# Last part of the shared experts: one pipeline over all pairs of token tiles

**Profiler page.** How to read it: one execution, slowest core, us unless ns; L and a number is a source line. 1 busy time by engine, 2 the same in 40 slices (tenths; PEclk the granted TensorE clock), 3 DMA queues, 4 the chain that set the end, 5 groups by cost and what they waited for, 6 DMA issues and landing times. The chain is left out here.

```text
span 9884.8 us, 111035 instructions
## 1 busy us (share of the span) xinstructions
PE 7301.2 (74%) x31008; PEld 4187.3 (42%) x31008; DVE 6513.3 (66%) x20184; ACT 2558.3 (26%) x3956; POOL 435.3 (4%) x321
## 2 busy tenths in 40 slices
PE   6999999978988999445606656656665579798596
PEld 1333333237954666333303333333333345565464
DVE  6777777731033666555499999999999558644201
ACT  3555555531011333111101111111111123222121
POOL 0000000000000000000000000000000034200202
PEclk8999999987565999667655665655565789998698
DMA  2222222211300000000000000000000000001123
GB/s 58 27 27 27 27 29 28 30 38 51 128 0 27 0 0 0 14 0 0 6 0 1 2 2 0 2 2 0 2 2 0 21 29 29 9 0 46 56 82 94
DMA packets 154035, 221.07 MB, mean 22 GB/s; under 512 B 41653, under 2 KB 108268, under 8 KB 151542
## 3 DMA queue, kind: packets, MB, share of 16 engines
q1 hardware_dynamic: 147574, 200.16, 8.7%
q0 software_dynamic: 6144, 16.79, 0.6%
HBM read 131.27 MB, written 34.47 MB: 17 GB/s over the span
## 5 line engine op out<-in xcount | busy, mean ns | idle before, releaser
L365 DVE TENSOR_REDUCE la_mx_half<-la_pM 128x1 f32<-128x512 f32 x2048 | 1329.2, 687 | 350.4 <-PE la_pM L568 345.8
L461 ACT ACTIVATE la_pt<-la_pS 128x1024 f32<-128x1024 f32 x1024 | 1024.2, 1025 | 799.4 <-PE la_pS L602 799.1
L568 PE MATMUL la_pM<-la_kS,la_qS 96*128 96x512 bf16 x2048 | 718.8, 390 | 39.8 <-DVE la_mx_half L365 19.9
L602 PE MATMUL la_pS<-la_qS,la_kS 99*128 99x512 bf16 x2048 | 612.0, 380 | 0.7
L616 PE MATMUL la_pO<-la_pt,la_v 128*17 128x512 f32 x4096 | 538.9, 598 | 0.0
L2141 PE MATMUL ds_ps<-ds_qm,ds_past 128*128 128x128 f32 x448 | 129.6, 441 | 520.8 <-issue 505.7
L1844 DVE SCALAR_TENSOR_TENSOR ds_states<-ds_states,ds_shrink,ds_update 128x256 f32<-128x256 f32 x1024 | 490.0, 478 | 0.0
L568 PEld LDWEIGHTS la_pM<-la_kS,la_qS 96*128 96x128 bf16 x2048 | 162.1, 97 | 750.2 <-DVE la_mx_half L365 672.5
L1838 DVE SCALAR_TENSOR_TENSOR ds_update<-ds_ks,ds_vs 128x256 f32 (+1 forms) x1024 | 426.5, 417 | 0.0
L1850 DVE TENSOR_REDUCE ds_peak<-ds_states 128x1 f32<-128x256 f32 x1024 | 421.9, 412 | 4.2 <-issue 4.1
L2058 PE MATMUL ds_ps<-ds_wqkv,ds_xnT 128*128 128x512 f32 (+1 forms) x512 | 323.8, 775 | 30.3 <-ACT ds_xnT L1930 30.3
(11 more groups left out here) (527 smaller groups left out, 14613.9 us busy)
## 6 DMA issues: line engine op xcount, KB each, us to landing
se_eW<-in_eW SPq DMA_DIRECT2D x32, 1024.0 KB, 6.7
se_eWg<-in_eWg SPq DMA_DIRECT2D x16, 1024.0 KB, 9.1
re_w<-in_re_w SPq DMA_DIRECT2D x16, 1024.0 KB, 9.5
la_qS<-la_qp SPq DMA_DIRECT2D x128, 96.0 KB, 2.7
la_kS<-la_kp SPq DMA_DIRECT2D x128, 96.0 KB, 3.1
mw_w<-in_mw_w SPq DMA_DIRECT2D x4, 2304.0 KB, 13.5
x_sb<-in_x SPq DMA_DIRECT2D x8, 1024.0 KB, 12.0
la_qS<-la_qp SPq DMA_DIRECT2D x128, 64.0 KB, 3.1
```

Of the source, the lines that this page charges most:

```text
L365: dve.tensor_reduce(mx_half[:, w // NPART, w % NPART // 8, w % 8 // 2, w % 2:w % 2 + 1], pM[:, bank, :], AX.X, ALU.max).then_inc(turn_take ...
L461: act.activation(pt[:, u % 4, :, :], pS[:, 2 * pr:2 * pr + 2, :], ACT.Exp).then_inc(p_ready, 1)
L568: pe.matmul(pM[:, bank, :], qS[0:QK_ROWS, place, t * P:(t + 1) * P], kS[0:QK_ROWS, place, half * HALF:(half + 1) * HALF], start=True, stop ...
L602: ins = pe.matmul(pS[:, 2 * pr + jj, :], kS[0:QK_ROWS + 3, place, kt * P:(kt + 1) * P], qS[0:QK_ROWS + 3, place, half * HALF:(half + 1) * ...
```

**Old kernel.**

| what | us |
|---|---|
| time, median | 9869.9 |
| the profiled execution, its time | 9886.59 |
| its span | 9884.8 |
| the stage of the change, first normalised tile to last addition | about 2708 to 3188, so 480 |
| TensorE in 2705 to 3190: products for scores (L1082) and bias (L1083) | 106.1 and 63.8 busy |
| the same: products for output (L1101) and bias (L1102) | 123.1 and 73.7 busy |
| the same: turns of the tiles (L1060) and of the softmax (L1094) | 28.1 and 32.0 busy |
| the same: folded weights (L1067, L1071, L1069) | 9.6, 9.0 and 4.8 busy |
| VectorE busy in 2705 to 3190 | 163.26 |
| ScalarE busy in 2705 to 3190 | 65.38 |

**Computes.**

```python
def _mha(q, k, v, Wq, bq, Wk, bk, Wv, bv, Wo, bo):      # H = 16 heads, dh = 16
    qh = (q @ Wq + bq).reshape(Bq, Lq, H, dh)
    kh = (k @ Wk + bk).reshape(Bq, -1, H, dh)
    vh = (v @ Wv + bv).reshape(Bq, -1, H, dh)
    scores = jnp.einsum('bqhd,bkhd->bhqk', qh, kh) / jnp.asarray(np.sqrt(dh), q.dtype)
    attn = jax.nn.softmax(scores, axis=-1)
    out = jnp.einsum('bhqk,bkhd->bqhd', attn, vh).reshape(Bq, Lq, Dm)
    return out @ Wo + bo
...
out = _mha(x, o, o, c_Wq, c_bq, c_Wk, c_bk, c_Wv, c_bv, c_Wo, c_bo)
```

**Change tried.** The loop over batches is replaced by one written-out sequence of 38 steps over all 32 pairs. In step n TensorE turns pair n+3, makes the scores of n+2, turns the softmax of n and makes the output of n-1; VectorE normalises pair n+4, works on the softmax of n+1 and n and adds the output of n-1; ScalarE copies and exponentiates between them. The folded weights have two copies each, and a batch's are made in three parts in the first three steps of the four pairs before it; they are copied by ScalarE and no longer by VectorE. The turned tiles, scores, and turned weights each have two banks, the output and the folded weights one. In the diff old lines are left out.

```diff
@@ -988,121 +990,163 @@
 def sb2(name, shape, dt=F32):
     return mem2.enter_context(nc.sbuf_tensor(f"se_{name}", shape, dt))
...
+Kbd, Vbd = sb2("Kbd", [P, KC, P]), sb2("Vbd", [P, KC, P])
+WqK, VWo, rowb = sb2("WqK", [P, 2, KC, HSL]), sb2("VWo", [P, 2, KC, D]), sb2("rowb", [1, 2, HSL])
 e_, pT = sb2("e", [P, 2, 2, HSL]), sb2("pT", [P, 2, 2, KC, P])
 top, total, inv = sb2("top2", [P, 2, 2 * NH]), sb2("total2", [P, 2, 2 * NH]), sb2("inv2", [P, 2, 2 * NH])
...
+top_ready, total_ready, inv_ready = sem("c_top_ready"), sem("c_total_ready"), sem("c_inv_ready")
+NPAIR = NT // 2
+PER = TB // 2
+XB, SB, PB, OB, FB = 0, 2, 4, 6, 7
+STEPS = range(-PER - 1, NPAIR + 1)
+def pair(n):
+    return 0 <= n < NPAIR
+def wait(eng, signal, n):
+    if n > 0:
+        eng.wait_ge(signal, n)
 with nc.Block() as block:
     @block.vector
     def _(dve):
...
+        def normalise(n, j):
+            g = 2 * n + j
+            if j == 0:
+                wait(dve, xnT_psum, n - 1)
+            dve.tensor_scalar(xn[:, 2 * (n % 2) + j, :], k.x[:, g, :], k.mean[:, g:g + 1], k.rstd[:, g:g + 1],
+                              ALU.subtract, ALU.mult).then_inc(xn_ready, 1)
+        for n in STEPS:
+            if (n + 5) % PER == 0 and (n + 5) // PER < B:
+                b = (n + 5) // PER
+                wait(dve, fold_psum, 3 * b)
+                for c in range(KC):
+                    for dst, src in ((Kbd, khT), (Vbd, vhT)):
+                        dve.tensor_tensor(dst[:, c, :].rearrange("p (h s) -> p h s", s=NS_), bd[:, :].rearrange("p (h s) -> p h s", s=NS_),
+                                          src[:, c, b * NS_:(b + 1) * NS_].unsqueeze(1).to_broadcast([P, P // NS_, NS_]), ALU.mult).then_inc(bd_ready, 1)
+            i, ahead = n % 2, (n + 1) % 2
+            s4 = ps[:, SB + ahead, :].rearrange("p (g s) -> p g s", s=NS_)
+            e4, e4_ahead = (e_[:, j, :, :].rearrange("p a (h s) -> p (a h) s", s=NS_) for j in (i, ahead))
+            if pair(n + 1):
+                dve.wait_ge(s_psum, n + 2)
+                dve.tensor_reduce(top[:, ahead, :], s4, AX.X, ALU.max).then_inc(top_ready, 1)
+            if pair(n):
+                dve.wait_ge(e_ready, n + 1)
+                dve.tensor_reduce(total[:, i, :], e4, AX.X, ALU.add).then_inc(total_ready, 1)
+            if pair(n + 1):
+                dve.wait_ge(top_ready, n + 2)
+                wait(dve, pT_psum, n)
+                dve.tensor_tensor(e4_ahead, s4, top[:, ahead, :].unsqueeze(2).to_broadcast([P, 2 * NH, NS_]), ALU.subtract).then_inc(s_ready, 1)
+            if pair(n):
+                dve.wait_ge(total_ready, n + 1)
+                dve.reciprocal(inv[:, i, :], total[:, i, :]).then_inc(inv_ready, 1)
+            if pair(n + 4):
+                normalise(n + 4, 0)
+            if pair(n):
+                dve.wait_ge(inv_ready, n + 1)
+                dve.tensor_tensor(e4, e4, inv[:, i, :].unsqueeze(2).to_broadcast([P, 2 * NH, NS_]), ALU.mult).then_inc(p_ready, 1)
+            if pair(n + 4):
+                normalise(n + 4, 1)
+            if pair(n - 1):
+                dve.wait_ge(out_psum, n)
+                xt = k.x[:, 2 * n - 2:2 * n, :]
+                dve.tensor_tensor(xt, xt, ps[:, OB, :].rearrange("p (a n) -> p a n", a=2), ALU.add).then_inc(x_done, 1)
+        dve.wait_ge(x_done, NPAIR)
     @block.scalar
     def _(act):
...
+        for n in STEPS:
+            if pair(n + 3):
+                act.wait_ge(xnT_psum, n + 4)
+                act.activation(xnT[:, :, (n + 3) % 2 * 2 * P:((n + 3) % 2 + 1) * 2 * P], ps[:, XB + (n + 3) % 2, :].rearrange("p (c q) -> p c q", c=KC),
+                               ACT.Copy).then_inc(xnT_ready, 1)
+            b, part = n // PER + 1, n % PER
+            if part < 3 and 0 <= b < B:
+                act.wait_ge(fold_psum, 3 * b + part + 1)
+                if part == 0:
+                    act.activation(rowb[:, b % 2, :], ps[0:1, FB, 0:HSL], ACT.Copy).then_inc(fold_ready, 1)
+                else:
+                    act.activation((None, WqK, VWo)[part][:, b % 2, :, :], ps[:, FB, :].rearrange("p (c n) -> p c n", c=KC), ACT.Copy).then_inc(fold_ready, 1)
+            if pair(n + 1):
+                act.wait_ge(s_ready, n + 2)
+                act.activation(e_[:, (n + 1) % 2, :, :], e_[:, (n + 1) % 2, :, :], ACT.Exp).then_inc(e_ready, 1)
+            if pair(n):
+                act.wait_ge(pT_psum, n + 1)
+                act.activation(pT[:, n % 2, :, :, :], ps[:, PB + n % 2, :].rearrange("p (a c q) -> p a c q", a=2, c=KC), ACT.Copy).then_inc(pT_ready, 1)
     @block.tensor
     def _(pe):
...
+        def turn(n):
+            pe.wait_ge(xn_ready, 2 * n + 2)
+            wait(pe, xnT_ready, n - 1)
+            for c in range(KC):
+                for a in range(2):
+                    ins = pe.transpose(ps[:, XB + n % 2, (c * 2 + a) * P:(c * 2 + a + 1) * P], xn[:, 2 * (n % 2) + a, c * P:(c + 1) * P], k.ident[:, :])
+            ins.then_inc(xnT_psum, 1)
+        def fold(b, part):
+            pe.wait_ge(bd_ready, (b + 1) * 2 * KC)
+            wait(pe, fold_ready, 3 * b + part)
+            if part == 0:
                 for c in range(KC):
...
+                    ins = pe.matmul(ps[0:1, FB, c * P:(c + 1) * P], cols[:, 5, c:c + 1], Kbd[:, c, :], start=True, stop=True)
+            if part == 1:
+                for m in range(KC):
+                    for c in range(KC):
+                        ins = pe.matmul(ps[:, FB, m * HSL + c * P:m * HSL + (c + 1) * P], w["cWqT"][:, c, m * P:(m + 1) * P], Kbd[:, c, :],
+                                        start=True, stop=True)
+            if part == 2:
                 for c in range(KC):
...
+                    ins = pe.matmul(ps[:, FB, c * D:(c + 1) * D], Vbd[:, c, :], w["cWo"][:, c, :], start=True, stop=True)
             ins.then_inc(fold_psum, 1)
...
+        def scores(n):
+            b = n // PER
+            pe.wait_ge(xnT_ready, n + 1)
+            wait(pe, s_ready, n - 1)
+            if n % PER == 0:
+                pe.wait_ge(fold_ready, 3 * b + 2)
+            for a in range(2):
+                dst = ps[:, SB + n % 2, a * HSL:(a + 1) * HSL]
+                for kc in range(KC):
+                    pe.matmul(dst, xnT[:, kc, (n % 2 * 2 + a) * P:(n % 2 * 2 + a + 1) * P], WqK[:, b % 2, kc, :], start=(kc == 0), stop=False)
+                ins = pe.matmul(dst, ones_row[:, :], rowb[:, b % 2, :], start=False, stop=True)
+            ins.then_inc(s_psum, 1)
+        for n in STEPS:
+            if pair(n + 3):
+                turn(n + 3)
+            if pair(n + 2):
+                scores(n + 2)
+            if n % PER < 3 and 0 <= n // PER + 1 < B:
+                fold(n // PER + 1, n % PER)
+            if pair(n):
+                pe.wait_ge(p_ready, n + 1)
+                wait(pe, pT_ready, n - 1)
                 for a in range(2):
                     for c in range(KC):
...
+                        ins = pe.transpose(ps[:, PB + n % 2, (a * KC + c) * P:(a * KC + c + 1) * P], e_[:, n % 2, a, c * P:(c + 1) * P], k.ident[:, :])
                 ins.then_inc(pT_psum, 1)
...
+            if pair(n - 1):
+                b = (n - 1) // PER
+                pe.wait_ge(pT_ready, n)
+                wait(pe, x_done, n - 1)
+                if (n - 1) % PER == 0:
+                    pe.wait_ge(fold_ready, 3 * b + 3)
                 for a in range(2):
...
+                    dst = ps[:, OB, a * D:(a + 1) * D]
                     for c in range(KC):
...
+                        pe.matmul(dst, pT[:, (n - 1) % 2, a, c, :], VWo[:, b % 2, c, :], start=(c == 0), stop=False)
                     ins = pe.matmul(dst, ones_row[:, :], cbo_row[:, :], start=False, stop=True)
                 ins.then_inc(out_psum, 1)
...
```

More of the change, by code:

```diff
@@ L989, in sb2 @@
                 return mem2.enter_context(nc.sbuf_tensor(f"se_{name}", shape, dt))
-            Kbd, Vbd, WqK, VWo, rowb = sb2("Kbd", [P, KC, P]), sb2("Vbd", [P, KC, P]), sb2("WqK", [P, KC, HSL]), sb2("VWo", [P, KC, D]), sb2("rowb", [1, HSL])
+            Kbd, Vbd = sb2("Kbd", [P, KC, P]), sb2("Vbd", [P, KC, P])
+            WqK, VWo, rowb = sb2("WqK", [P, 2, KC, HSL]), sb2("VWo", [P, 2, KC, D]), sb2("rowb", [1, 2, HSL])
             e_, pT = sb2("e", [P, 2, 2, HSL]), sb2("pT", [P, 2, 2, KC, P])
@@ L997, in slot_experts @@
                 "s_psum", "s_ready", "e_ready", "p_ready", "pT_psum", "pT_ready", "out_psum", "x_done"))
-            step = sem("step_c")
-            NPAIR = TB // 2
+            top_ready, total_ready, inv_ready = sem("c_top_ready"), sem("c_total_ready"), sem("c_inv_ready")
[8 more added lines that the diff above has]
+                    eng.wait_ge(signal, n)
             with nc.Block() as block:
@@ L1002, in _ @@
                 def _(dve):
[L1003 to L1035, removed]
@@ L1036, in _ @@
-                    dve.wait_ge(x_done, NT // 2)
+                    def normalise(n, j):
[39 more added lines that the diff above has]
```

(14 more changed lines are left out.)

**Predicted.** TensorE was taken to bound the stage, about 480 of 9870 us. Thirty-two steps at 291 plus 20 for filling and draining gave about 310, 170 less; with some slow clock 155 less, so 9715 us, range 9680 to 9845.

**Effect.** New time over old: 0.9823, so faster.

The changed kernel takes 9703.57 us (median of four runs, 9682.32 to 9709.3) against 9870.8 before (9866.57 to 9889.0): a ratio of 0.9823, 95% interval 0.9804 to 0.9843, 167 us less. The profiled execution has a span of 9707.5 us, 177 less than before, and the stage of the change accounts for it.

What follows compares the result with a forecast made beforehand.

Steps and rivals of the forecast that it cites:

- TensorE bounds the stage, and the clock decides between 310 us and 530: Stage of about 480 us, TensorE busy 431 of 485: after the change about 310 at 2.4 GHz, 530 at 1.2.
- The drops of the clock follow the holes at the batch heads: TensorE's clock, 0.62 on average, drops after holes such as 1.70 us before a batch's first scores; the change removes batch heads.
- The turns and folds between the pairs make longer dense stretches: Turns and folds among the pairs' products on TensorE were to give the high clock for most of the stage.
- The rival that the clock would never rise: Burst of sixteen turns spread in fours, so TensorE stays slow: stage 530 us, kernel about 9920; slower overall given 0.11.
- A step costs 8.8 us at 2.4 GHz, and 0.3 of wait: TensorE per step: scores 3.37, output as much, softmax turn 0.66, turning two tiles 0.75, folds 0.65; wait for VectorE's softmax 0.3.
- Some of it stays slow, 155 us less instead of 170: Part of the stage was expected to stay at the slow clock, cutting the gain from 170 to 155 us.

**Why the prediction was right, and where a step failed.**

Forecast were 9715 us, in a range of 9680 to 9845; the kernel takes 9703.57. The main cause is the granted clock of TensorE. The stage shrank from about 480 to about 300 us, and 146 us of that are the same products at another clock: 431.41 us busy at 0.62 before, 285.71 us at 0.89 after. The other part, some 36 us, is time in which TensorE stood between products.

- *TensorE bounds the stage, and the clock decides between 310 us and 530.* It did. That the bias products, which have a single row, keep the clock down among the pairs was tried by itself: with those of the kernel before replaced by products of full height (128 rows), which leaves the bias out of the sums, and with all holes and waits still there, the clock rose to 0.96 and the kernel took 9721.44 us.
- *The drops of the clock follow the holes at the batch heads.* As the account of the kernel before, this step failed. With those holes filled by throwaway products it took 9877.33 us, as long as ever, and the clock only came to 0.69 in the profiled execution. In the trace of before the fall stands within some 2 us of the head in three of eight batches and about 9 us behind it, among the waits of the pairs, in four; one batch has the same holes and no fall. What told more was the make-up of the pairs: two added full-height products in each pair brought the clock to 0.85 and 9786.61 us, while two added one-row products, which fill the same wait, left it at 0.60 and cost 63 us. Yet holes are a cause too where one-row products stand around them: seven of 2.0 us put into the changed kernel were each followed by a fall within 2 us, and the kernel took 38 us more, of which 13.8 are the holes.
- *The turns and folds between the pairs make longer dense stretches.* The clock came out as this step said, for a reason the prediction had only half: turns and folds are for the most part full-height work between the one-row products. In the changed kernel the clock fell twice among the steps, each time in a step without a part of the folds and behind a wait of 0.71 us, and was back after 10 to 17 us; four more such steps with the same wait kept it up. The rival that the clock would never rise, as the turns come in fours now, did not come: the clock was at 1.00 from 2720 us on, the two spells apart, until the drain. That the spreading alone does this in the changed kernel, with its turns and folds bunched again, was not tried. Full-height work added to the pairs of the kernel before is enough to lift the clock to 0.85 with all batch heads in place; how the gain divides between the spread work and the heads that are gone is not shown.
- *A step costs 8.8 us at 2.4 GHz, and 0.3 of wait.* Both were put too high. Four steps without a fall took 33.3 us (2862.39 to 2895.65 us in the trace), 8.3 each with the wait. Turning two tiles had been put at 0.75 and takes 0.49 (2778.59 to 2779.08), the softmax turn at 0.66 and takes 0.44 (2807.64 to 2808.08). Waits for VectorE's softmax come to 4.3 us among the steps (six of 0.71), as against 9.6 forecast; 6.2 more stand in the drain.
- *Some of it stays slow, 155 us less instead of 170.* The profiled span is 177 us shorter and the medians differ by 167. That the forecast came so near has luck in it. The steps came out about 25 us shorter than put (32 times 9.1 less 8.3), which paid for the slow spells: some 13 us in the middle (two groups of four steps took 41.2 and 38.1 us instead of 33.3), and more in the drain, where TensorE waits 3.56 us for the softmax and runs the last pairs at 1.2 GHz.

The Trainium skill, in TensorE: Matmul & The Clock Gate, Part 1, says that the slow clock is the default and that activity releases it, and names two states, 1.2 and 2.4 GHz. The records here agree with the two states: four records of a 128x256 product take 1.13 us or about 2.08, with values between where the clock changes. In the kernel before, the clock came back during the sixteen turns of a batch whenever it had been down. In its section on HAM oscillation the page of the Trainium skill puts falls down to gaps in which TensorE waits 3 to 5 us for a transfer. Here the drain agrees with that: the products run at 2.4 GHz ahead of a wait of 3.56 us and at 1.2 behind it. Among the pairs it is otherwise: in the changed kernel holes of 2.0 us were enough seven times, and in the kernel before filling the gaps at the batch heads left the clock at 0.69. The measurement decides.

**What to carry to other kernels.**

Where a stage is bound by TensorE, read its granted clock before counting its waits: here the same products took 431 us or 286. One-row products that add a bias can cost more than their own time: those of this stage were busy 137.5 us, full-height products in their place 78.8, and the kernel took 148 us less, not 59. Spread other full-height work among them, or do without them, and measure the clock. A hole that precedes a fall in the trace is not thereby its only cause: fill it with throwaway work and look again, and put one into the kernel that runs fast as well.

**What the hardware showed that was not expected.**

Adding products to a stage that TensorE bounds made the kernel 83 us faster, as the clock went from 0.62 to 0.85. And a busy TensorE is not always a fast one: with two more one-row products in each pair it was busy 94% of the stage, at a clock of 0.60, while with full-height products in place of the bias products it was busy 80% (246.82 of 310 us), at 0.96.
